# Moving an edge group's score work behind the first quarter of the sums of the group ahead

**Profiler page.** One profiled execution on the slowest core, in us unless ns is written; L12 is line 12 of the kernel. 1 busy time (PEld: TensorE's weight loads), 2 busy tenths in 40 slices (PEclk: granted clock), 3 DMA queues, 4 the chain that ended last, 5 costly groups with the idle time before them and its releaser, 6 DMA issues.

```text
span 3263.4 us, 42095 instructions
## 1 busy us (share of the span) xinstructions
PE 2649.4 (81%) x11512; PEld 2059.3 (63%) x11512; DVE 2011.6 (62%) x5437; ACT 1548.7 (47%) x3387; POOL 2236.8 (69%) x2193
## 2 busy tenths in 40 slices
PE   8657776888798888879888887556279998899997
PEld 6546555566575666656656565445158787788886
DVE  7445557677686676768667676676656465454222
ACT  5325544555555455455455554334145554454443
POOL 0277777777777777777777777775576677676544
PEclk9879988999899899989999998778579999999998
DMA  8797766566566665666656655564867676666553
GB/s 274 243 296 207 198 180 167 162 174 178 163 185 166 172 182 159 177 175 177 177 162 174 181 164 159 156 183 116 283 180 165 161 169 155 134 137 147 99 89 56
DMA packets 397607, 561.17 MB, mean 172 GB/s; under 512 B 71881, under 2 KB 317919, under 8 KB 397194
## 3 DMA queue, kind: packets, MB, share of 16 engines
q0 software_dynamic: 123696, 298.61, 35.6%
q1 hardware_dynamic: 196441, 170.69, 18.1%
q10 hardware_dynamic: 77161, 88.52, 10.4%
HBM read 402.45 MB, written 169.70 MB: 175 GB/s over the span
## 4 chain that ended last, share of the span: by engine, by line
PE 59%; DMA 11%; POOL 9%; ACT 8%; issue 7%; DVE 5%; ACTq 0%; SPq 0%; POOLq 0%; DVEq 0%
PE bank L1297 22%; DMA rows<-table,srcix 8%; PE bank L1096 7%; PE bank L2274 7%; PE bank L2261 7%; PE bank L1085 5%; POOL rows L1233 4%; POOL out L2352 2%; PE bank L1058 2%; POOL sorted_d L1737 1%; PE bank L606 1%; PE bank L607 1%; PE bank L866 1%; DMA out<-x_y,x_dest 1%; ACT L1337 1%
## 5 line engine op out<-in xcount | busy, mean ns | idle before, releaser
L1233 POOL DMA_INDIRECT rows<-table,srcix x1661 | 1598.2, 962 | 506.0 <-issue 358.3
L1297 PE MATMUL bank<-rows,onehot 128*128 128x272 f32 x3328 | 929.3, 427 | 56.2 <-ACT fout L1351 50.9
L1351 ACT ACTIVATE fout<-bank 128x272 f32<-128x272 f32 x1664 | 639.8, 397 | 573.3 <-PE bank L1297 529.1
L1297 PEld LDWEIGHTS bank<-rows,onehot 128*128 128x128 f32 x3328 | 667.2, 208 | 243.4 <-ACT fout L1351 77.7
L1443 DVE TENSOR_TENSOR rows<-rows,bank 128x1024 f32<-128x1024 f32 x416 | 483.9, 1212 | 180.4 <-ACT rows L1342 179.9
L2352 POOL DMA_INDIRECT out<-x_y,x_dest x203 | 328.5, 1618 | 245.8 <-DMA out<-x_y,x_dest 186.9
L2261 PE MATMUL bank<-x_int,x_w1c 128*128 128x256 f32 (+1 forms) x1696 | 383.4, 381 | 22.9 <-issue 20.1
L2274 PE MATMUL bank<-e_w,x_ht 128*128 x1624 | 372.8, 382 | 7.1 <-issue 3.6
L2261 PEld LDWEIGHTS bank<-x_int,x_w1c 128*128 128x128 f32 x1696 | 319.6, 196 | 72.5 <-issue 29.4
L2300 ACT ACTIVATE x_ht<-bank,x_b1c 128x256 f32<-128x256 f32 (+1 forms) x424 | 171.9, 461 | 357.3 <-PE bank L2261 357.2
L2274 PEld LDWEIGHTS bank<-e_w,x_ht 128*128 128x128 f32 x1624 | 302.2, 191 | 49.1 <-issue 11.8
(11 more groups left out here) (404 smaller groups left out, 3248.4 us busy)
## 6 DMA issues: line engine op xcount, KB each, us to landing
frag<-fout ACTq DMA_DIRECT2D x104, 544.0 KB
rows<-table,srcix POOLq DMA_INDIRECT x1661
x_in<-sorted_d SPq DMA_DIRECT2D x97, 260.0 KB
x_b2c<-in_L_ffn_b SPq DMA_DIRECT2D x106, 128.0 KB, 3.5
frag<-in_x ACTq DMA_DIRECT2D x1, 13416.0 KB
table<-hr SPq DMA_DIRECT2D x24, 544.0 KB, 3.9
xs<-in_x SPq DMA_DIRECT2D x24, 512.0 KB, 5.9
xg<-in_x SPq DMA_DIRECT2D x24, 512.0 KB, 6.3
```

Of the source, the lines that this page charges most:

```text
L1233: p.indirect_dma_start(out=B.rows[b][:, j, :], out_offset=None, in_=B.table[:, :], in_offset=bass.IndirectOffsetOnAxis(ap=B.srcix[:, col:c ...
L1297: pe.matmul(B.banks[2 + c % 3][:, 0:ROW], B.onehot[k % 2][:, j, :], B.rows[k % NR][:, j, :], start=True, stop=True).then_inc(S.sum, 1)
L1351: a.activation(B.fout[k % 2][:, j, :], B.banks[2 + c % 3][:, 0:ROW], ACT.Copy).then_inc(S.ev, 1)
```

**Old kernel.**

| what | value |
|---|---|
| time, median of 3 runs (lowest to highest) | 3270.32 us (3267.18 to 3273.89) |
| the profiled execution: its own time / its span | 3264.85 us / 3263.4 us |
| busy PE (TensorE) / POOL (GpSimd) / DVE (VectorE) / ACT (ScalarE) | 81% / 69% / 62% / 47% of the span |
| mean granted TensorE clock | 0.909 |
| indirect gathers on POOL | 1661, mean 962 ns, 506.0 us idle in front of them in all |
| last gather on POOL starts | 2256.78 us after the start of the span |
| last barrier of the edge stage passed on POOL, by its next instruction | 2298.53 us |

**Reference program.**

```python
h = jnp.einsum('ni,hif->hnf', x, W)
s_src = jnp.einsum('hnf,hf->hn', h, a_src)
s_dst = jnp.einsum('hnf,hf->hn', h, a_dst)
ea = (s_src[:, src] + s_dst[:, dst]).T
ea = jnp.where(ea > 0, ea, NEG_SLOPE * ea)
m = jax.ops.segment_max(ea, dst, num_segments=num_nodes)
ea = jnp.exp(ea - m[dst])
s = jax.ops.segment_sum(ea, dst, num_segments=num_nodes)
ea = ea / (s[dst] + EPS)
wf = hn[src] * ea[:, :, None]
out = jax.ops.segment_sum(wf, dst, num_segments=num_nodes)
```

**Change tried.** Per group, while the sums of group k run:

- TensorE turned the scores of group k+1 ahead of the first quarter of the sums of group k; it now does so behind it. The turn of the weights moves from behind the second quarter to behind the third.
- ScalarE copied the scores of group k+1 at the end of group k-1; it now does so behind the copies of the first quarter of group k. The exponential and the copy of the weights move behind the third quarter.
- VectorE made the one-hot of group k+1 behind the scores of that group; it now makes it, and the flags where the destination changes, in front of them, with the first step of the other work in between. Three waits change with the new order.

No instruction is added or dropped and no tile changes. The second to last group had the late order before and keeps it.

```diff
     def turn_scores(k):
-        pe.wait_ge(S.oh, 2 * k + (2 if k == GROUPS - 1 else 0))
+        pe.wait_ge(S.oh, 2 * (k + 1) if k else 0)
...
     for k in range(GROUPS):            # TensorE
+        sums(k, 0)
         if early:
             turn_scores(k + 1)
-        sums(k, 0)
         beside()
         sums(k, 1)
         beside()
+        sums(k, 2)
+        beside()
         if early:
             turn_weights(k + 1)
-        sums(k, 2)
-        beside()
-        if more and not early:
+        elif more:
             turn_scores(k + 1)
         sums(k, 3)
...
-    copy_scores(1)
     for k in range(GROUPS):            # ScalarE
         copy_sums(k, 0)
+        if early:
+            copy_scores(k + 1)
         beside()
         copy_sums(k, 1)
+        beside()
+        if more and not early:
+            copy_scores(k + 1)
+        copy_sums(k, 2)
         if early:
             exp_scores(k + 1)
         beside()
         if early:
             copy_weights(k + 1)
-        elif more:
-            copy_scores(k + 1)
-        copy_sums(k, 2)
-        beside()
         copy_sums(k, 3)
...
-        if k + 3 < GROUPS:
-            copy_scores(k + 2)
         beside()
...
     def one_hot(k):
-        v.wait_ge(S.inb, min(k + 1, GROUPS - 1))
+        v.wait_ge(S.inb, max(k, 1))
...
     for k in range(GROUPS):            # VectorE
         weigh(k, 2)
         weigh(k, 3)
-        if more and not early:
+        if more:
             one_hot(k + 1)
+            breaks(k + 1)
+        beside()
         if more:
-            breaks(k + 1)
             edge_scores(k + 1)
-        beside()
-        if early:
-            one_hot(k + 1)
         beside()
         beside()
```

More of the change, by code:

```diff
@@ L1450, in edges_vector @@
     for k in range(GROUPS):
-        more, early = k + 1 < GROUPS, k + 2 < GROUPS
+        more = k + 1 < GROUPS
         weigh(k, 2)
         weigh(k, 3)
-        if more and not early:
+        if more:
             one_hot(k + 1)
+            breaks(k + 1)
+        beside()
         if more:
-            breaks(k + 1)
             edge_scores(k + 1)
-        beside()
-        if early:
-            one_hot(k + 1)
         beside()
```

**Predicted.** GpSimd's gather stream was taken to pace the edge stage, with nothing removed from its 2104 us; only 2 to 3 us were to be won at the stage's end. 3270.3 - 2.5 gave about 3268 us, range 3260 to 3276.

**After the run.** Run time went up by 1.8%.

| | before | after |
|---|---|---|
| time, median (lowest to highest) | 3267.83 us (3261.15 to 3273.89), 8 runs | 3327.13 us (3318.76 to 3332.09), 8 runs |
| ratio to before, 95% interval | | 1.0182 (1.0166 to 1.0197) |
| profiled execution: its own time / its span | 3264.85 / 3263.4 us | 3330.47 / 3329.1 us |

The change makes the kernel 1.8% slower, 59 us. The mean granted TensorE clock does not explain it: 0.912 in the profiled run after, 0.909 before.

What follows compares the result with a forecast made beforehand.

Steps and rivals of the forecast that it cites:

- What bounds the stage before: Edge stage: GpSimd's 1661 gathers pace it, 1598 + 506 = 2104 us, about 20.3 us for a group of 16.
- the three row buffers keep it from feeling how the sums are ordered: Edge stage: three row buffers shield GpSimd's gathers from the new order of TensorE's sums; nothing removed from the 2104 us.
- room in them: Edge stage: ScalarE waits 68.7 us in 500 for rows, VectorE 74.8 for turned scores; filling these only moves the waits.
- The gain at the end: Behind the last gather: followers some 5 us behind, 2 to 3 us of it won, barrier at 2298.53 earlier by that.
- The way to the other side that was named: Edge stage: moved work collides with gathers' issuing, 10 ns more each adds 17 us, 3285 us; slower by over 0.2%: 0.12.

**Why the prediction was wrong.**

**What bounds the stage before: right.** The prediction read that GpSimd's 1661 gathers, 20.3 us for a group, pace the edge stage and that no other engine holds them up. With gathers of 960 and 962 ns, against 962 before, two variants of the changed kernel without the new wait (the constant that the one-hot reads put into another PSUM bank; VectorE's old order put back) came back to the time of before (1.0005 and 0.9998 of it).

**The step that failed: "the three row buffers keep it from feeling how the sums are ordered".** In these runs the buffers hid a delay, but not a slower rate. They let the gathers run ahead for as long as the engines behind need on average no more than 20.3 us for a group. The prediction looked at each engine's waits, saw room in them, put a one-hot of about 2.3 us in every group at nothing, and never added up the loop that the new wait closes. The main cause of the 59 us is that wait: the turn of group k+1's scores on TensorE now waits for VectorE's one-hot of the same group, which VectorE makes only when it has scaled group k's rows, which need group k's turned weights, which TensorE turns two quarters of sums and three steps of other work behind group k's scores. In one group of the trace the loop took 22.25 us: 13.64 from turned scores to turned weights, 0.84 to the first scaled row, 5.31 of scaling, 2.36 of one-hot, 0.10 back to TensorE. From 600 to 2000 us every turn of scores started 0.10 us behind that one-hot, the loop took 21.3 us on the mean, and the gathers of a group 21.0 against 20.2 before. The row buffers filled, gathers waited up to 7.4 us for one, and GpSimd lost 57.6 us of the 65.6 us by which the profiled run was slower; 7.7 us more came behind the last gather. With the one constant that the one-hot reads (the ramp) in another PSUM bank, so that in the steady loop nothing but this wait was gone, the kernel took 3259.18 us against 3260.85 for the kernel before beside it; TensorE's 216.5 us of unnamed idle time in front of the turned scores went with it.

**That it is the loop's length and not the wait as such** is shown by the run that kept the wait and turned the weights one quarter of sums earlier: 3272.53 us, 1.0034 of before, with no gather held up. The loop passes through both places, so shortening either restores the gathers' pace. The moves on TensorE and ScalarE alone cost nothing (0.9998 of before). Moving the one-hot with its wait alone cost 0.65% (3281.6 us): it added 5.1 us of idle time to the gathers, and 17 us between the last gather and the barrier in the profiled run. So the wait seems to have a price in the last groups, where the merge is, that the pace of the gathers does not show; with the weights turned earlier, too, 15 us of delay arose behind the last gather. In the one such group that was looked at, steps of the merge held VectorE in front of the scaling and the one-hot, and TensorE's turn of the scores waited 9.29 us; no run tested this.

**The gain at the end: the size was not there.** The prediction expected 2 to 3 us from shorter work behind the last gather. In the changed kernel that stretch, from the start of the last gather to the barrier, grew from 41.8 to 49.5 us. Without the wait it was 40.5 us in both variants: about 1.2 us of gain in the profiled runs, too little to be seen in the times.

**The way to the other side that was named, a slower gather, did not happen:** its mean was 961 ns against 962. The prediction did note that the one-hot moves onto VectorE's chain, but counted it as a cost only for the last groups.

**Why there is a wait at all.** In the code the ramp lies in PSUM bank 0, and the turned scores are written to other columns of the same bank. The Trainium skill, "PSUM — Partial Sum Buffer", section "PSUM bank collisions raise a hardware error", states that two engines may not touch the same bank and partition quadrant at once even at different columns, and that semaphores have to guard PSUM by bank and quadrant, or more simply by bank. No run here was made to let two engines meet in a bank, so none shows a collision; what the runs show is the price of keeping them apart in this order, 1.8%, and that a constant in a bank whose writer is already ordered behind its reader costs nothing (1.0005).

**What to carry to other kernels.**

When an order changes across engines that each run in order, write down the loop from one iteration's instruction to the same instruction of the next, through every wait and every instruction queued in front, and compare its length with the pace of the engine that binds; room in each engine's own waits did not show it here. By the same reasoning more buffers in front of such a loop would only put off the loss; no run tried it. A constant that shares a PSUM bank with something written every iteration can bring a wait along when an order changes; here it cost nothing where the bank's writer was already behind the reader.

**What the runs showed that was not expected.**

A wait for a semaphore of another engine can stand in the profile as "issue": the 216.5 us in front of the turned scores had the one-hot on VectorE as their releaser, as told only by the 0.10 us between its end and TensorE's start (in all 66 groups from 600 to 2000 us) and by their vanishing with the wait. And a large named wait can be harmless: VectorE's idle time for weights was 547 us in the slow kernel and 471 us in one as fast as before, against 180 us in the kernel before.
